# Label axis of an adjacency tile moved from outermost to innermost in a two-direction graph-attention kernel

### What does this kernel compute?

```python
adj_f = adj.astype(jnp.float32)                     # (2, 2048, 2048, 11), int32
row_zero = exp_v.sum(-1) == 0
q_exp = jnp.where(row_zero[..., None], 0.0, q[:, None, :])
self_feat = jnp.concatenate([exp_v, q_exp], axis=-1) @ W_self.T + b_self
output = self_feat
for d in range(2):
    A = adj_f if d == 0 else jnp.swapaxes(adj_f, 1, 2)
    A = A[:, :, :20, :]
    cond = A.sum(-1)                                # over the 11 labels
    vb = A @ w_bias + b_bias                        # over the 11 labels
    # 16 heads, keys and values from the first 20 rows:
    # aff = where(cond > 0, q k / sqrt(32), -9e15) + vb; softmax over the 20; values; Wout[d]
    output = output + _gat_attention(self_feat, cond, vb, Wq[d], bq[d], Wk[d], bk[d], Wout[d], bout[d])
return exp_v + relu(output)
```

### What was edited?

The adjacency tile is declared, loaded and laid out by the host as entries by labels, and no longer as labels by entries. Each of the eleven label operations now reads 160 elements with a step of 11 elements (44 bytes), where it read runs of 40 neighbours. The reduction now reads 11 neighbours for each of its sums, where it stepped by 40 elements (160 bytes). The load moves the same bytes to each partition in one contiguous run, as before.

```diff
-        adj_sb = sb("adj_sb", [P, TPG, L, DM], I32)
+        adj_sb = sb("adj_sb", [P, TPG, DM, L], I32)
...
-            adj_l = [adj_sb[:, :, j, :] for j in range(L)]
+            adj_l = [adj_sb[:, :, :, j] for j in range(L)]
...
-                ins = nc.vector.tensor_reduce(cond[:, :, :], adj_sb[:, :, :, :].rearrange("p t l m -> p t m l"),
-                                              AX_X, ALU.add)
+                ins = nc.vector.tensor_reduce(cond[:, :, :], adj_sb[:, :, :, :], AX_X, ALU.add)
...
-    a0 = adj[:, :, :NG, :].transpose(0, 1, 3, 2)
-    a1 = adj[:, :NG, :, :].transpose(0, 2, 3, 1)
-    a = np.concatenate([a0, a1], axis=3).reshape(groups, TPG, P, L, DM).transpose(0, 2, 1, 3, 4)
+    a0 = adj[:, :, :NG, :]
+    a1 = adj[:, :NG, :, :].transpose(0, 2, 1, 3)
+    a = np.concatenate([a0, a1], axis=2).reshape(groups, TPG, P, DM, L).transpose(0, 2, 1, 3, 4)
```

### What does the profiler show before the change?

The page is one execution under the profiler, slowest core; times in us unless marked ns, Lnnn a source line. Parts: engine busy times, 40 slices in busy tenths (PEclk is TensorE's granted clock), DMA queues, the critical chain, the costliest instruction groups (busy, mean ns, idle before and its releaser), DMA issues.

```text
span 347.2 us, 6542 instructions
## 1 busy us (share of the span) xinstructions
PE 336.4 (97%) x2098; PEld 302.5 (87%) x2098; DVE 292.9 (84%) x535; ACT 132.7 (38%) x295; POOL 77.9 (22%) x115
## 2 busy tenths in 40 slices
PE   4999999999999999999999999999999999999996
PEld 3877767989998999899989998999899989998895
DVE  6876974989798989898989888988898889888782
ACT  5886446422423332333333333333333333333321
POOL 8100002112222222222222222222222222222200
PEclk9999999999999999999999999999999999999999
DMA  7997060042225322442144224422442245130201
GB/s 237 366 328 275 1 245 9 14 135 93 91 68 190 122 93 69 173 134 91 60 169 146 78 73 166 149 68 83 162 146 61 98 150 161 63 123 13 80 32 60
DMA packets 22090, 42.30 MB, mean 122 GB/s; under 512 B 4115, under 2 KB 4115, under 8 KB 22076
## 3 DMA queue, kind: packets, MB, share of 16 engines
q1 hardware_dynamic: 22076, 42.12, 35.9%
HBM read 33.53 MB, written 8.39 MB: 121 GB/s over the span
## 4 chain that ended last, share of the span: by engine, by line
PE 59%; DVE 27%; issue 5%; ACT 5%; DMA 2%; DVEq 1%; ACTq 0%; SPq 0%
PE outP L307 25%; PE lgP L307 23%; DVE cond L720 7%; PE auxP L307 4%; PE trP L493 4%; DVE m_sb L742 4%; DVE mx L749 3%; DVE w L770 3%; DVE m_sb L751 3%; PE trP L307 3%; ACT rs_junk L554 2%; ACT xh L551 2%; DVE m_sb L786 2%; DVE vb L708 1%; DMA xT_sb<-in_wqT 1%
## 5 line engine op out<-in xcount | busy, mean ns | idle before, releaser
L904 POOL TENSOR_TENSOR xl<-xT_sb,xh 128x512 fp32r<-128x512 f32 x32 | 41.3, 1291 | 234.5 <-ACT xh L551 234.5
L626 ACT ACTIVATE m_sb<-trP 128x512 f32<-128x512 f32 x32 | 19.1, 598 | 122.3 <-PE trP L493 122.3
L307 PE MATMUL lgP<-g_hi,xh 128*128 (+1 forms) x256 | 61.0, 320 | 0.4 <-DVE m_sb L742 0.3
L307 PE MATMUL lgP<-g_hi,xl 128*128 (+1 forms) x256 | 58.4, 310 | 0.0
L307 PE MATMUL lgP<-g_lo,xh 128*128 (+1 forms) x256 | 58.2, 309 | 0.0
L307 PE MATMUL outP<-ws_hi,xh 128*128 128x512 f32 x128 | 52.8, 412 | 0.0
L307 PE MATMUL outP<-ws_lo,xh 128*128 128x512 f32 x128 | 50.2, 392 | 0.0
L307 PE MATMUL outP<-ws_hi,xl 128*128 128x512 f32 x128 | 50.2, 392 | 0.0
L307 PEld LDWEIGHTS outP<-vblk,m_sb 128*128 128x128 f32 x384 | 47.7, 192 | 2.4
L617 ACT ACTIVATE m_sb<-m_sb 128x640 f32<-128x640 f32 x32 | 23.6, 739 | 63.0 <-DVE m_sb L751 35.2
L307 PE MATMUL outP<-vblk,m_sb 128*128 (+2 forms) x384 | 45.4, 268 | 0.0
(11 more groups left out here) (168 smaller groups left out, 517.7 us busy)
## 6 DMA issues: line engine op xcount, KB each, us to landing
xT_sb<-in_xT SPq DMA_DIRECT2D x32, 256.0 KB, 2.9
x_sb<-in_x SPq DMA_DIRECT2D x32, 256.0 KB, 2.8
out<-m_sb SPq DMA_DIRECT2D x32, 256.0 KB, 2.0
adj_sb<-in_adj SPq DMA_DIRECT2D x8, 880.0 KB, 4.5
xT_sb<-in_wqT SPq DMA_DIRECT2D x6, 256.0 KB, 4.7
xT_sb<-in_wselfT SPq DMA_DIRECT2D x4, 256.0 KB, 4.4
x_sb<-in_wselfT SPq DMA_DIRECT2D x4, 256.0 KB, 4.8
x_sb<-in_wkT SPq DMA_DIRECT2D x4, 256.0 KB, 3.9
```

The source lines that it names most:

```text
L307: return nc.tensor.matmul(o, a, b, start=start, stop=stop, skip_group_check=True)
L626: nc.scalar.activation(wT[:, 0:4 * P], trP[:, 0, :], ACT.Copy).then_inc(tr_copied, 1)
L904: nc.gpsimd.tensor_tensor(xl[:, s, :, :], xT_sb[:, s, :, :], xh[:, s, :, :].bitcast(F32), ALU.subtract).then_inc(xl_ready, 1)
```

### What were the times without the change?

| what | value |
|---|---|
| median of 3 runs | 349.04 us |
| lowest and highest | 348.94 and 349.59 us |
| span of the profiled execution | 347.2 us |
| TensorE (PE) busy | 336.4 us (97%) |
| VectorE (DVE) busy | 292.9 us (84%) |
| ScalarE (ACT) busy | 132.7 us (38%) |
| GpSimd (POOL) busy | 77.9 us (22%) |
| granted TensorE clock | 9 tenths or more in each of the 40 slices |
| adjacency loads | 8 of 880 KB, 4.5 us to landing each |
| share of the reduction over labels (L720) in the chain that ended last | 7% |

### What was predicted before the run?

TensorE was taken to bound the steady part. From 349.04 us, 5.2 won at waits, 0.7 lost in the groups and 0.9 added in the preparation gave 345.4 us, range 343.3 to 348.6.

### What happened to the run time?

The edit cost 5.6% of the run time.

The changed kernel takes 368.99 us (median of 4 runs, 368.83 to 369.42) where the kernel before, on the same chip, takes 348.99 us: a ratio of 1.056, with a 95% interval of 1.053 to 1.059. It is 20 us slower. The span of the profiled execution went from 347.2 to 367.1 us.

A forecast was written before the change was run, and what follows sets the result against it.

The forecast's parts named there:

- TensorE bounds the steady part at 8.55 us a tile: Steady part, four tiles of 128 rows a group: an undisturbed tile lasts 8.55 us from transposes to transposes on TensorE.
- at most 5.2 us can be won: Steady part: two stretched tiles lose 0.74 us a group, in seven of eight groups, at most 5.2 us.
- The reduction would fall from 3.5 to 2.0 to 2.2 us: VectorE's reduction, read contiguously: from 3523 ns to 2.0 to 2.2 us, about 1.4 us less for each group.
- The label operations would rise by 0.14 us each: VectorE's eleven label operations, stride of 44 bytes: 383 to about 525 ns each, 1.5 us for each group.
- 1.26 us of slack at w: Two tiles later: first part of w ends at 160.50 us, 1.26 us ahead of transposes, taking up nearly all label cost.
- 0.1 us lost in each group: Steady part: allowance for label cost left over after slack and earlier start, 0.7 us in all.
- The sum: Whole kernel: 349.04 - 5.2 + 0.7 + 0.9 = 345.4 us.
- The rival named for a slower outcome: Reduction slow for its eleven-element sums, stays at 3.5 us while labels pay 0.14 us each: about 353 us; slower 0.11.
- The preparation lost 1.5 us in place of 0.9: Preparation: first group's labels, between weight splits, add an estimated 0.9 us of their 1.5.
- the old waits: Steady part: two tiles stretched by VectorE's next-group work, 0.49 + 0.25 us a group, both ended by the reduction's gain.

### Why was the prediction wrong?

The forecast was 345.4 us, faster; measured were 368.99 us, 5.6% slower than the kernel before.

The main cause of the outcome is a hold between VectorE and GpSimd that the longer label operations brought about. In two of the four tiles of a group, VectorE writes six row flags per partition into w just behind label operations that prepare the next group. In the kernel before this write began 0.21 and 0.08 us ahead of GpSimd's product of 512 columns (the instruction that subtracts the rounded x from x) and took 0.17 us. In the changed kernel the 3 and the 2 label operations ahead of it are 0.31 and 0.25 us longer, the write begins 0.10 and 0.18 us behind the product's start, and it stands until the product is done: 1.20 and 1.27 us. The two holds put w about 2 us later in each of the seven groups that prepare a next one, on top of 1.3 us from the label operations themselves, where w had 1.26 us to spare. With only this write moved ahead of the labels, the changed kernel took 347.55 us (ratio 0.9945 to the kernel before); the same move in the kernel before changed nothing (ratio 1.0011). With only GpSimd's product cut in four pieces, the write waited 0.40 and 0.44 us and the kernel took 351.19 us.

This behaviour agrees with the Trainium skill, page SBUF — State Buffer, section Who interferes with whom: a tensor_scalar of VectorE in a two-port mode and a GpSimd instruction exclude each other for a whole instruction, and whoever comes second waits. The trace agrees, with ends 0.02 and 0.03 us apart; which mode the write ran in is shown by no run here. By recorded starts it does not agree everywhere: a scalar operation recorded 0.08 us ahead of GpSimd's product was held too.

Point by point:

- TensorE bounds the steady part at 8.55 us a tile, and at most 5.2 us can be won: right. With the contiguous reduction and label operations in runs of neighbours, four tiles took 34.25 us and the kernel 344.29 us.
- The reduction would fall from 3.5 to 2.0 to 2.2 us: right, 1.97 us.
- The label operations would rise by 0.14 us each: nearly right, 0.125 us for ten of them and 0.07 us for the first.
- The label cost would be taken up by 1.26 us of slack at w, with 0.1 us lost in each group: right for the labels themselves, wrong for the kernel. With the hold taken away and the labels as long as in the change, a group took 34.37 us, 0.17 above four undisturbed tiles, and the kernel 347.55 us; in its trace the preparation held about 3 us at half clock and ended 0.9 us later than in the changed kernel (77.23 against 76.34 us).
- The step that failed is the conclusion drawn from it, that the slack takes up nearly all of the cost: the later times on VectorE were worked out by adding the longer durations to the old starts and keeping every other duration. In place of 0.1 us lost in each group, the tile that ends in the wait alone was 2.1 us too long (10.66 us). One duration depends on where it falls. The sum asked what waits for VectorE, and never what GpSimd would be doing when VectorE's instructions came later. The trace of the kernel before had the warning in it: the other small write of row flags, two elements a partition, took 0.10 to 0.87 us there with its middle at 0.73 us. One of them began at 142.84 us, behind the start of GpSimd's product at 142.27, and ended at 143.60 us beside the product's 143.57: the same hold, in a place where the sum had it as fixed work.
- What followed from the hold was also missing. TensorE stood still once in each of seven groups, for 1.9 to 2.0 us in six of them and 1.4 us in one, and behind five of the seven waits its granted clock was 0.50, 1.2 GHz, for about 3 us, which made a tile 1.5 us longer. With TensorE kept busy in the wait by matmuls whose result nobody reads, the clock stayed at 2.4 GHz in the loop and the kernel took 361.39 us, 7.6 us less than the changed kernel at the same late w.
- The rival named for a slower outcome, a reduction that stays at 3.5 us, did not happen: it took 1.97 us.
- The preparation lost 1.5 us in place of 0.9. About 0.45 us of it was there before the first label operation ran, which leaves about 1.0 for the labels, near the forecast: TensorE waited 1.42 us behind them there, and a part came back later.

The 20 us are thus made up of +14.3 us in tiles that end in a wait for w, +9.2 us in the tiles behind them (7.4 of it the clock), +1.5 us in the preparation and -5.2 us won at the old waits.

The longer time of the strided reads agrees with the Trainium skill, page SBUF — State Buffer, section Door 1: The DMA port swizzle (why `[64,N]` ≈ `[32,N]`), whose note says that SBUF is accessed in lines of 16 bytes and that each step to a new line has a price. The trace agrees in this: steps of 44 and of 160 bytes both leave such a line with every element, and cost nearly the same. Steps of 44 bytes cost 0.125 us on 160 elements, 0.78 ns each; steps of 160 bytes cost (3523 - 1971) / 1760 = 0.88 ns each.

### What carries over to other kernels?

Before adding a duration to VectorE's program, look at what GpSimd runs at the same time: a small scalar operation that starts a tenth of a microsecond behind a GpSimd instruction can last as long as that instruction (1.20 us here, in place of 0.17). An operation of a few elements whose duration varies between 0.1 and 1 us in the trace is such a place; issue it ahead of variable work, where nothing runs on GpSimd, or cut GpSimd's instruction short. And a wait of TensorE near 2 us may cost more than itself, since the clock can be halved behind it (1.5 us more in the next tile here).

### What did the runs show of the hardware that was not expected?

- A hold ends with the GpSimd instruction under way and not with the whole row of them: with the product in four pieces it lasted 0.40 and 0.44 us, where the four together took 1.72 and 1.84 us.
- It can also stretch an instruction whose start is recorded ahead of GpSimd's: an added label product of 160 elements was recorded at 160.93 us, GpSimd's product at 161.01 us, and the added one took 1.48 us in place of 0.36. Recorded 0.10 us ahead (89.70 and 89.80 us) the same instruction was not held.
- In the loop of the changed kernel, standstills of TensorE of 1.9 to 2.0 us were followed by about 3 us at half clock in five of six cases, and one of 1.4 us was not; in the kernel before with added work, waits of 0.2 to 0.56 us never were.
- In the preparation, all four kernels traced with the longer label operations have a standstill of 1.39 to 1.45 us. It was followed by half clock in three of them, for about 3 us with the flag write moved (1.43 us) and with GpSimd's product in pieces (1.39 us), for about 6.5 us with TensorE kept busy in the loop (1.45 us), and not in the changed kernel itself (1.42 us). What decides between such cases stays open.
